# Graph attention with layer norm: three V tiles computed between the scores of the second tile, and G of the next pair two steps earlier

**Profiler page.** How to read it: one execution, slowest core, us unless ns; L and a number is a source line. 1 busy time by engine, 2 the same in 40 slices (tenths; PEclk the granted TensorE clock), 3 DMA queues, 4 the chain that set the end, 5 groups by cost and what they waited for, 6 DMA issues and landing times.

```text
span 1092.5 us, 16537 instructions
## 1 busy us (share of the span) xinstructions
PE 1058.3 (97%) x5348; PEld 624.1 (57%) x5348; DVE 869.0 (80%) x1522; ACT 441.9 (40%) x1026; POOL 15.5 (1%) x34
## 2 busy tenths in 40 slices
PE   7999989999999999999999999999999999999986
PEld 4555544565565655655656556556565565565554
DVE  4662598878978879789789698897896987977992
ACT  3441454245424533454245234542452444424330
POOL 0000000000000000000000000000000000000000
PEclk9998998999999999999999999999999999999998
DMA  5232232323332324233334241333332423324132
GB/s 183 87 86 82 83 96 83 111 59 117 103 108 78 115 84 132 53 107 109 91 96 120 84 131 51 106 108 77 110 116 92 116 64 102 114 71 113 38 77 63
DMA packets 97807, 104.25 MB, mean 95 GB/s; under 512 B 12924, under 2 KB 82812, under 8 KB 94457
## 3 DMA queue, kind: packets, MB, share of 16 engines
q1 hardware_dynamic: 97784, 103.96, 31.9%
HBM read 61.32 MB, written 6.81 MB: 62 GB/s over the span
## 4 chain that ended last, share of the span: by engine, by line
issue 99%; POOL 0%; POOLq 0%; DVE 0%
POOL rstd L328 0%; POOLq L326 0%; POOLq L328 0%; DVE y L609 0%; POOL identity L320 0%; POOL identity L324 0%; POOLq L324 0%; POOL eps L322 0%; POOL minus_half L321 0%; POOLq L812 0%
## 5 line engine op out<-in xcount | busy, mean ns | idle before, releaser
L660 PE MATMUL bank<-xT,G 128*128 128x512 f16 (+1 forms) x728 | 265.7, 365 | 15.5 <-DVE G L523 15.5
L661 PE MATMUL bank<-xT,G 128*128 128x512 f16 (+1 forms) x728 | 265.4, 365 | 0.0
L662 PE MATMUL bank<-xT,G 128*128 128x512 f16 (+1 forms) x728 | 265.4, 364 | 0.0
L660 PE MATMUL bank<-V,pT 128*128 128x512 f16 x676 | 257.1, 380 | 4.9 <-DMA pT<-probs 4.9
L407 ACT ACTIVATE probs<-probs,exp_bias 128x512 f32<-128x512 f32 (+1 forms) x182 | 123.5, 680 | 336.4 <-DVE total L587 318.7
L661 PE MATMUL bank<-V,pT 128*128 128x512 f16 x676 | 257.0, 380 | 0.0
L662 PE MATMUL bank<-V,pT 128*128 128x512 f16 x676 | 257.0, 380 | 0.0
L537 DVE SCALAR_TENSOR_TENSOR probs<-bank,r_all,adj_t 128x512 f32<-128x512 f32 (+1 forms) x182 | 128.8, 708 | 67.9 <-PE bank L662 65.0
L568 DVE STREAM_TRANSPOSE probs<-pairs 128x512 uint32<-128x512 uint32 x156 | 161.6, 1117 | 0.0
L334 ACT ACTIVATE adj_t<-adj_t 128x512 f32<-128x512 f32 (+1 forms) x182 | 100.2, 583 | 114.5 <-DMA adj_t<-in_adj_dram 114.5
L560 DVE TENSOR_TENSOR pairs<-probs,pairs 128x512 f16<-128x512 f32 x156 | 105.8, 732 | 36.4 <-ACT pairs L334 36.1
(11 more groups left out here) (70 smaller groups left out, 783.2 us busy)
## 6 DMA issues: line engine op xcount, KB each, us to landing
adj_t<-in_adj_dram SPq DMA_DIRECT2D x25, 1663.5 KB, 6.9
pT<-probs SPq DMA_DIRECT2D x312, 64.0 KB, 2.0
pT<-probs SPq DMA_DIRECT2D x312, 48.0 KB, 1.9
x_in<-in_x_dram SPq DMA_DIRECT2D x50, 256.0 KB, 2.6
out_dram<-y SPq DMA_DIRECT2D x25, 256.0 KB, 2.1
adj_t<-in_adj_dram SPq DMA_DIRECT2D x1, 1455.6 KB, 8.2
probs<-in_L_gnn_W_q_dram SPq DMA_DIRECT2D x4, 256.0 KB, 4.5
adj_t<-in_L_gnn_W_v_dram SPq DMA_DIRECT2D x4, 256.0 KB, 5.6
```

Source lines behind the costliest of these rows:

```text
L660: nc.tensor.matmul(dst, lhs[0], rhs[0], start=(j == 0), stop=False)
L661: nc.tensor.matmul(dst, lhs[0], rhs[1], start=False, stop=False)
L662: return nc.tensor.matmul(dst, lhs[1], rhs[0], start=False, stop=(j == n - 1))
```

**Timings so far.**

| | before |
|---|---|
| time, median of 3 | 1094.89 us |
| profiled execution: its time, its span | 1094.31 us, 1092.5 us |
| TensorE matmul (PE) busy | 1058.3 us, 97% |
| VectorE (DVE) busy | 869.0 us, 80% |
| ScalarE (ACT) busy | 441.9 us, 40% |
| mean granted TensorE clock | 0.988 |
| TensorE waits for G (VectorE) | 15.5 us in 12 waits, the longest 7.0 us |
| TensorE waits for x_in (DMA) | 4.9 us in 3 waits, the longest 3.5 us |
| TensorE waits for pT (DMA) | 4.9 us, one wait |

**Task.**

```python
# x: (3327, 512) f32, adj: (3327, 3327) f32 of zeros and ones, W: (512, 512), b: (512,)
q = x @ W_q.T + b_q
k = x @ W_k.T + b_k
v = x @ W_v.T + b_v
z = (1 / sqrt(512)) * (q @ k.T) * adj
z = where(z == 0.0, -10000.0, z)
h = relu(softmax(z, axis=1) @ v)
out = layernorm(x + h)          # over the last axis, eps 1e-5, no weights
```

**Patch.** Before, all V tiles were computed ahead of the first scores. Now tiles 23, 24 and 25 are computed in steps 7, 8 and 9 of pair 0, behind the scores of that step. The loop over pairs at the front is two pairs shorter, and the transposes of tiles 22, 23 and 24 follow each other without V products. WvT has to live longer, so it moves from `probs[1]` to `pT`; the first move of squares into pT waits until all V products are done. `g_columns` goes from step 11 to step 9, and G of the next even tile is taken in step 11 instead of 12, in all pairs.

```diff
--- before.py
+++ after.py
@@ -58,7 +58,8 @@
     LAG_N = LAG_V + BLOCKS
 
 
-    G_STEP, G_EVEN_STEP, G_ODD_STEP = BLOCKS + 4, BLOCKS + 5, 4
+    G_STEP, G_EVEN_STEP, G_ODD_STEP = BLOCKS + 2, BLOCKS + 4, 4
+    LATE_V = {BLOCKS: TILES - 3, BLOCKS + 1: TILES - 2, BLOCKS + 2: TILES - 1}
     assert TILES % 2 == 0 and BLOCKS % 2 == 1 and D == BLK
 
 
@@ -124,7 +125,7 @@
         wq_in = probs[0][:, 0:KD * D].rearrange("p (k n) -> p k n", k=KD)
         bk_rows = pairs[0][:, :, :].rearrange("p n h -> p (n h)").bitcast(f32).rearrange(
             "p (k n) -> p k n", k=KD)
-        WvT = probs[1][:, 0:KD * D].bitcast(f16).rearrange("p (k h n) -> p k h n", k=KD, h=2)
+        WvT = pT[:, 0:KD * D, :].rearrange("p n h -> p (n h)").rearrange("p (k h n) -> p k h n", k=KD, h=2)
 
         bank = [ctx.enter_context(nc.psum_tensor(f"bank{i}", [P, BLK], f32)) for i in range(8)]
         score_bank, t_bank, o_bank, g_bank = bank[0:4], bank[2:4], bank[4:6], bank[6:8]
@@ -273,6 +274,10 @@
             def move_squares(t, odd, g):
 
                 sp.wait_ge(group_turned[g], t + 1)
+                if isinstance(t, int) and t == 0 and g == 0:
+                    sp.wait_ge(v_product, TILES)
+                    for free in pT_free:
+                        sp.sem_inc(free, 1)
                 sp.wait_ge(pT_free[g], t + 1)
                 for i in range(QUADS):
                     for j in range(QUADS):
@@ -300,8 +305,6 @@
             sp.wait_ge(a_product, KD)
             sp.wait_ge(g_bias_product, 1)
             load_adj(1, 1)
-            for free in pT_free:
-                sp.sem_inc(free, 1)
             for p in range(2):
                 for j in range(STEPS):
                     sp_step(p, j)
@@ -368,12 +371,19 @@
                 act.wait_ge(wv_transposed, k + 1)
                 copy(WvT[:, k, 0, :], w_bank[k][:, :], WV_SCALE).then_inc(wvT_high, 1)
             prepare_pair(0)
-            with act.Fori(1, PAIRS - 1) as p:
+            with act.Fori(1, PAIRS - 3) as p:
                 prepare_pair(p)
+            for c in range(TILES - 5, TILES - 2):
+                take_transposed_x(c, c % 2)
+                finish_r(c, c % 2)
+                if c == TILES - 5:
+                    take_v(TILES - 6, 0)
 
 
             act.wait_ge(g_bias_product, 1)
             copy(g_bias[:, :], w_bank[0][:, 0:KD], G_SCALE).then_inc(g_bias_ready, 1)
+            take_transposed_x(TILES - 2, 0)
+            finish_r(TILES - 2, 0)
             for k in A_ORDER:
                 act.wait_ge(a_product, A_ORDER.index(k) + 1)
                 copy(A[:, k, 0, :], w_bank[k][:, :], A_SCALE).then_inc(a_high, 1)
@@ -424,10 +434,10 @@
 
             take_transposed_x(TILES - 1, 1)
             finish_r(TILES - 1, 1)
-            take_v(TILES - 2, 0)
+            take_v(TILES - 5, 1)
             take_g(0, 0)
             take_g(0, 1)
-            take_v(TILES - 1, 1)
+            take_v(TILES - 4, 0)
             for b in range(BLOCKS):
                 scale_adj(0, 0, b)
 
@@ -447,6 +457,8 @@
                     square(t, odd)
                 if j == G_EVEN_STEP and not (isinstance(p, int) and p + 1 >= PAIRS):
                     take_g(p + 1, 0)
+                if isinstance(p, int) and p == 0 and j in LATE_V:
+                    take_v(LATE_V[j], LATE_V[j] % 2)
 
             for p in range(2):
                 for j in range(STEPS):
@@ -511,8 +523,15 @@
                                                in1=WvT[:, k, 0, :], op0=ALU.mult, op1=ALU.subtract
                                                ).then_inc(wvT_low, 1)
             prepare_pair(0)
-            with dve.Fori(1, PAIRS - 1) as p:
+            with dve.Fori(1, PAIRS - 3) as p:
                 prepare_pair(p)
+            for c in range(TILES - 5, TILES - 2):
+                take_transposed_x(c, c % 2)
+                dot_r(c, c % 2)
+                if c == TILES - 5:
+                    take_v(TILES - 6, 0)
+            take_transposed_x(TILES - 2, 0)
+            dot_r(TILES - 2, 0)
             for k in A_ORDER:
                 dve.wait_ge(a_high, A_ORDER.index(k) + 1)
                 nc.vector.scalar_tensor_tensor(out=A[:, k, 1, :], in0=w_bank[k][:, :], scalar=A_SCALE,
@@ -713,8 +734,12 @@
                         last.then_inc(wv_transposed, 1)
 
             prepare_pair(0)
-            with pe.Fori(1, PAIRS - 1) as p:
+            with pe.Fori(1, PAIRS - 3) as p:
                 prepare_pair(p)
+            transpose_x(TILES - 5, 1)
+            v_rows(TILES - 6, 0)
+            transpose_x(TILES - 4, 0)
+            transpose_x(TILES - 3, 1)
 
 
             pe.wait_ge(wk_loaded, 16)
@@ -723,6 +748,7 @@
                     last = nc.tensor.matmul(w_bank[0][:, m:m + 1], wk_in[:, k, m * P:(m + 1) * P], bq_cols[:, k:k + 1],
                                             start=(k == 0), stop=(k == KD - 1))
             last.then_inc(g_bias_product, 1)
+            transpose_x(TILES - 2, 0)
             for m in A_ORDER:
                 if m == 0:
                     pe.wait_ge(g_bias_ready, 1)
@@ -772,15 +798,17 @@
                         last.then_inc(pT_free[g], 1)
 
             transpose_x(TILES - 1, 1)
-            v_rows(TILES - 2, 0)
+            v_rows(TILES - 5, 1)
             pe.wait_ge(a_low, KD)
             g_columns(0)
-            v_rows(TILES - 1, 1)
+            v_rows(TILES - 4, 0)
 
             def pe_step(p, j):
                 t, odd, b = tile_of(p, j, 0)
                 if exists(t):
                     scores(t, odd, b)
+                if isinstance(p, int) and p == 0 and j in LATE_V:
+                    v_rows(LATE_V[j], LATE_V[j] % 2)
                 if j == G_STEP and not (isinstance(p, int) and p + 1 >= PAIRS):
                     g_columns(p + 1)
                 t, odd, b = tile_of(p, j, LAG_V)
```

**Outcome.** New time over old: 1.0027, so close to no change.

The changed kernel took 1097.2 us (median of 20 runs, 1094.14 to 1102.63), against 1094.87 us for the kernel before (20 runs, 1091.13 to 1098.54). The ratio is 1.0027, 95% interval 1.0015 to 1.0039: a small loss, clear of the scatter.

What follows compares the result with a forecast made beforehand. TensorE, busy for 97% of the span, was taken as the bound. Pair 0 starting 5.2 us earlier but G coming later moved the end about +1 us, less up to 1.5 of clock: 1094.5 us, range 1087.5 to 1100.

Steps and rivals of the forecast that it cites:

- front: Before pair 0: 7.8 us of V products leave, about 2.6 us stays as a wait, so pair 0 starts 5.2 us earlier.
- pair 0: Pair 0, starting 5.2 us earlier: VectorE takes 25.4 us from step 8 to G, which comes at 167.5 instead of 166.5.
- clock at the start of pair 1: First matmuls after the wait for G: up to 1.5 us less if the clock doesn't fall in a shorter gap.
- 8.4 us is the most that can be won ahead of pair 1: End of pair 0: TensorE's 6.96 us wait for G of tile 2, plus about 1.5 us from the half-pace start.
- 2.6 us stays as a wait for x: Front, transposes of tiles 22 and 23 without V products between: the load of x can't keep up, about 2.6 us remains.
- VectorE is held at V of tile 23 by ScalarE's wait for adj: Pair 0, step 7: adj lands at 140.3, VectorE has its half of V at 142.1 and only then starts step 8.
- pair 0 starts 5.2 us earlier, and a shorter gap may give back up to 1.5 us of clock: Front and start of pair 1: 7.8 us leaves, 2.6 us stays; up to 1.5 us less if the clock doesn't fall.
- g_columns in step 9 holds back every pair: Scores of steps 10 and 11: 0.6 us lost in each of 11 pairs, 1102 us; slower by over 0.5%: 0.13.

Runs made afterwards that it cites:

- the first edit: Changed kernel, with ScalarE copying the late V tile ahead of scaling adj in steps 7, 8 and 9 of pair 0: 1099.03 us, ratio 1.0046.
- the changed front alone: Changed kernel with tiles 23 to 25 of V again computed ahead of the first scores and G in steps 11 and 12 as before: 1103.19 us, ratio 1.0074.

**Why the prediction was wrong in direction, and what cost the 2.3 us.**

The main cause of the loss is that pair 0 grew by more than the front shrank. Three V products, 7.8 us of TensorE work, went into pair 0, and TensorE's idle time there fell by only 1.7 us (6.96 to 5.30), because G of the next tile, made through ScalarE and VectorE, came later as well. So pair 0, from its first score to pair 1's, went from 46.08 to 52.18 us: 6.1 us more. The front gave back 3.3 us in the traces. The order inside pair 0 is what made the loss: with ScalarE copying V ahead of scaling adj and `g_columns` one step later, pair 0 took 49.3 us and the kernel 1094.67 us, level with the kernel before (ratio 0.9998, 0.9985 to 1.001), where the changed kernel stood at 1.0027 (1.0015 to 1.0039).

The forecast had the cost of pair 0 right and the front and the clock wrong. In microseconds up to the first score of pair 1:

| | forecast | in the traces |
|---|---|---|
| front | -5.2 | -3.3 |
| pair 0 | +6.2 | +6.1 |
| clock at the start of pair 1 | -1.5 to 0 | 0 (its first scores took 0.5 more) |
| sum | -0.5 to +1 | +2.8 |

By the medians the change cost 2.3 us, where 0.4 us of gain was forecast.

- **"8.4 us is the most that can be won ahead of pair 1": not reached, since TensorE's idle time there fell by only 1.7 us.** The remaining gap was forecast right: TensorE out of work at 162.2 and G at 167.5 leave 5.3 us, and 5.30 us was measured.
- **"2.6 us stays as a wait for x": right.** 2.63 us was measured. With V products between them, transposes of x come every 3.03 us, and each of the two buffers of x has 6.06 us to be freed and loaded again; x of tiles 21 and 23, with one V product left between them, still came 6.26 us apart (78.46 and 84.72), so TensorE met the load. Putting the g_bias product there cut the wait to 1.02 us.
- **"VectorE is held at V of tile 23 by ScalarE's wait for adj": right, to 0.1 us.** The times of the forecast give 4.2 us of idle time there and 2.3 us for the next two tiles; measured were 4.27, and 1.38 + 1.02. From VectorE's step 8 to the end of G it was forecast at 25.4 us and took 25.4 (145.68 to 171.07). The 6.6 us from the fill to the landing of adj count from the end of the fill (138.84), not from the 138.4 that the forecast names.
- **What was missing, without harm to the sum: a second path just as long.** I added up VectorE's chain alone. TensorE's order (three V tiles and `g_columns` ahead of the scores of block 10) had block 10 ready at about 159.2, and VectorE came for it at 159.91, 0.7 us later. So taking away VectorE's wait alone shortened pair 0 by 0.5 us and turned it into a wait of 2.33 us for block 10; with `g_columns` moved as well, pair 0 was 2.9 us shorter than in the changed kernel. Overlooking it made the first edit look worth 4 us when it was worth half a microsecond.
- **The step that failed: "pair 0 starts 5.2 us earlier, and a shorter gap may give back up to 1.5 us of clock".** The start of pair 0 came only 3.3 us earlier, counted from x of tile 22. The forecast put any change of the clock in the front at nothing. TensorE stood idle there for 2.63 us and then ran 128x1 matmuls, and it had the lower clock for 10.2 us of the front, against 6.9 us before. The thin matmuls took 5.77 us instead of 4.78 and the transposes behind them 1.09 instead of 0.60; with the A matmuls this is 1.6 of the missing 1.9 us. In the kernel with V copied ahead of scaling adj, whose front has the same instructions, the lower clock lasted 6.8 us, and the front was shorter by just the 5.2 us (35.6 against 40.8). The clock at pair 1 gave nothing back either: the first matmul took 0.61 us as before, and from it to the first product with V it was 4.55 us (4.05 before). Granted clock (the column before the DMA share) of the changed kernel, of the kernel before, and of the kernel with G alone moved, whose front has the same instructions as before:

```profile
85.00:90.00 5.00, 5.00 (x33) 5.00 (x31) 1.30 (x3) 0.89 (x2) 0.00 (x0) 0.64 0.45 136
90.00:95.00 5.00, 5.00 (x13) 3.08 (x14) 1.30 (x3) 1.07 (x3) 0.00 (x0) 0.50 0.79 310
```

```profile
85.00:90.00 5.00, 5.00 (x33) 3.24 (x31) 2.75 (x8) 2.14 (x5) 0.00 (x0) 1.00 0.56 159
90.00:95.00 5.00, 5.00 (x24) 4.26 (x25) 0.56 (x1) 0.17 (x1) 0.00 (x0) 0.60 0.57 234
```

```profile
85.00:90.00 5.00, 5.00 (x27) 2.63 (x26) 3.80 (x8) 1.62 (x4) 0.00 (x0) 1.00 0.52 133
90.00:95.00 5.00, 5.00 (x37) 4.28 (x36) 0.69 (x1) 1.01 (x3) 0.00 (x0) 1.00 0.75 309
```

- At 0.50 TensorE has the lower of its two levels, 1.2 GHz, and it had it from an earlier point in the changed kernel; in the third kernel the clock never fell there, and the same front took 3.3 us less than in the trace of before. So of the front's terms, the 7.8 us and the 2.6 us are firm, and the clock's is a spread of some 3 us that one trace can't settle. In the five traces of a front with the wait of 2.1 to 2.6 us for x the lower clock lasted 6.8 to 13.6 us, in the two of a front without it 0 and 6.9: a hint that the wait itself brings it on, not more. The Trainium skill (TensorE: Matmul & The Clock Gate, Part 1: The HAM clock gate) says that the number of slow matmuls at the start of a kernel varies between runs of the same kernel. The traces here show such a variation further in, with thin matmuls of 5.06 and 6.73 us in two executions of one kernel.
- **"g_columns in step 9 holds back every pair": rightly given little weight.** With G two steps earlier and nothing else, the steady loop kept its 73.3 us a pair, pair 0 got 2.1 us shorter, and the kernel took 1092.86 us against 1094.06 (ratio 0.9992, 0.9983 to 1.0001). It does stand in the way in pair 0, behind the late V tiles.

What stays open: how much of the front's loss is typical. Executions with a lower mean granted clock (0.984 to 0.987) are mostly the longer ones in these kernels, and in the changed kernel 9 of 20 had one, from 1096.95 to 1102.63 us. Two such executions of other kernels were traced, and in both the lower clock shows in the front: 10.3 us of it in one of 1100.87 us, 13.6 us in one of 1096.27 us. With the changed front alone the kernel took 1103.19 us, 9 us above before, while its two traced executions, 1098.60 and 1100.87 us, are only 4.5 and 6.4 us above it; with V copied ahead of adj it took 1099.03 us in six runs, though its trace has every stretch at least as short as the changed kernel's. No execution near 1103 us was traced, so for these the clock is the likely reason, not a shown one.

**What to carry to other kernels.**

Work moved into an engine's idle time has to be followed through every engine that takes part in it: here TensorE had 7 us to spare, but each V tile also needs ScalarE and VectorE, and these were the engines that TensorE was waiting for. In an in-order engine, place a short take-over ahead of an instruction that may wait for a load, and after removing the longest wait ask which path is next; here it was 0.7 us behind. Work that is taken from between loads uncovers them, so put other work in its place: the g_bias product there cut the wait for x from 2.63 to 1.02 us in the trace. And an idle stretch can cost clock behind it, so give a forecast that opens one a term for that.

**What the runs showed of the hardware.**

By the granted clocks, TensorE's clock fell during the stretch of thin matmuls (128x1) or within 0.4 us of it in six of the eight traces, in one already during the wait for x ahead of it, and in one not at all, though its front has the same instructions as the kernel before. 32 of the thin matmuls took 3.63 us at full rate (twice), and 4.78 to 6.83 us where the clock fell before or during them. Each microsecond at the lower level made a front of the same instructions about half a microsecond longer (37.4 to 40.8 us with 0 and 6.9 us of it). In the A product, two 128x512 float32 matmuls started 0.86 us apart at the lower level (91.73 and 92.59 in the changed kernel) and 0.43 us apart on average where the clock never fell (32 in 13.8 us). I had not expected a spread of 3 us from one such place, more than the whole effect of the change.
